# Norms split into two halves of tokens inside their neighbouring stages, and four layers written out, in a fused transformer kernel

**Profile.** How to read it: one execution, slowest core, us unless ns; L and a number is a source line. 1 busy time by engine, 2 the same in 40 slices (tenths; PEclk the granted TensorE clock), 3 DMA queues, 4 the chain that set the end, 5 groups by cost and what they waited for, 6 DMA issues and landing times. The chain is left out here.

```text
span 1559.4 us, 28285 instructions
## 1 busy us (share of the span) xinstructions
PE 1385.5 (89%) x11171; PEld 833.0 (53%) x11171; DVE 929.0 (60%) x2376; ACT 739.8 (47%) x1524; POOL 156.4 (10%) x216
## 2 busy tenths in 40 slices
PE   5799898889999878998899879988689899997998
PEld 4444454556445554544444544445335677774776
DVE  4558465654667645866467645866544577775333
ACT  2468323232378434864368434864233466664121
POOL 1213000200013100322013200312000000000000
PEclk9999999999999999999999999999898899998999
DMA  3100001010000000000000000000010200000000
GB/s 110 73 10 3 1 1 50 32 62 1 1 22 2 1 20 21 3 1 19 1 22 3 0 20 21 2 2 19 1 56 1 111 1 2 1 1 1 1 1 14
DMA packets 5594, 27.74 MB, mean 18 GB/s; under 512 B 672, under 2 KB 3040, under 8 KB 4704
## 3 DMA queue, kind: packets, MB, share of 16 engines
q1 hardware_dynamic: 5472, 25.98, 4.5%
HBM read 25.46 MB, written 0.52 MB: 17 GB/s over the span
## 5 line engine op out<-in xcount | busy, mean ns | idle before, releaser
L652 DVE TENSOR_REDUCE minus_max<-ps 128x2 f16<-128x1024 f32 (+2 forms) x320 | 252.2, 826 | 90.8 <-PE ps L642 90.4
L1000 ACT ACTIVATE scratch<-ps 128x512 f32<-128x512 f32 (+1 forms) x480 | 231.5, 537 | 59.0 <-PE ps L899 52.8
L163 PE MATMUL ps<-pick 128*128 128x512 f16 x546 | 159.7, 401 | 45.5 <-PEq L80 15.5
L973 POOL TENSOR_SCALAR_AFFINE_SELECT scratch<-scratch 128x512 f32<-128x512 f32 x160 | 99.6, 635 | 628.1 <-ACT scratch L1000 628.1
L1146 PEld LDWEIGHTS ps<-weights,hidden 128*128 128x128 f32 x1216 | 144.1, 192 | 28.9 <-issue 24.0
L1146 PE MATMUL ps<-weights,hidden 128*128 128x128 f32 x1216 | 144.5, 275 | 3.9 <-DVE hidden L1199 3.9
L899 PE MATMUL ps<-stacks 32*128 32x512 f16 (+3 forms) x640 | 141.8, 301 | 0.2
L913 PE MATMUL ps<-scratch,stacks 128*32 128x256 f32 (+2 forms) x1600 | 125.4, 395 | 0.0
L1199 DVE TENSOR_TENSOR hidden<-hidden,ps 128x512 f32<-128x512 f32 x88 | 60.3, 687 | 100.7 <-ACT hidden L1179 100.2
L1179 ACT ACTIVATE hidden<-ps 128x512 f32<-128x512 f32 x88 | 52.5, 597 | 141.2 <-PE ps L1125 141.2
L163 PEld LDWEIGHTS ps<-pick 128*128 128x128 f16 x546 | 48.4, 101 | 115.4 <-issue 52.7
(11 more groups left out here) (285 smaller groups left out, 2339.2 us busy)
## 6 DMA issues: line engine op xcount, KB each, us to landing
weights<-in_l3f SPq DMA_DIRECT2D x1, 4184.0 KB, 12.4
weights<-in_l2a SPq DMA_DIRECT2D x5, 707.5 KB, 4.3
weights<-in_l1f SPq DMA_DIRECT2D x1, 3076.0 KB, 10.3
weights<-in_l2b SPq DMA_DIRECT2D x4, 768.5 KB, 4.2
weights<-in_l0f SPq DMA_DIRECT2D x1, 2756.0 KB, 9.2
weights<-in_l3x SPq DMA_DIRECT2D x1, 2126.0 KB, 8.1
weights<-in_l0x SPq DMA_DIRECT2D x1, 2114.0 KB, 9.7
weights<-in_l2f SPq DMA_DIRECT2D x1, 1616.5 KB, 6.6
```

What stands on the lines that cost most here:

```text
L163: core.nc.tensor.matmul(core.ps[:, SPIN_BANK, :] if bank is None else bank, left, right, start=True, stop=True)
L652: return core.nc.vector.tensor_reduce(core.minus_max[:, u % 2, i, first:first + HROWS + 1:HROWS], banks[:, :, 0:(i + 1) * P], AX.X, ALU.ma ...
L973: nc.gpsimd.affine_select(diagonal, diagonal, pattern=[[0, HPC], [1, P]], compare_op=ALU.is_ge, fill=0.0, base=0, channel_multiplier=-1).t ...
L1000: nc.scalar.activation(core.head_probs[:, (u % 2) * HPC + k % HPC, at:at + w], ring_bank(place_of_tile(n))[:, 0:w], ACT.Exp, scale=float(H ...
```

**Starting point.**

| | before |
|---|---|
| time, median of 3 runs (lowest to highest) | 1559.31 us (1558.9 to 1560.41) |
| the profiled execution: its own time, its span | 1561.08 us, 1559.4 us |
| TensorE matmul busy | 1385.5 us, 89%, 11171 instructions |
| VectorE busy | 929.0 us, 60%, 2376 instructions |
| ScalarE busy | 739.8 us, 47%, 1524 instructions |
| mean granted TensorE clock | 0.97 |
| `spin` matmuls (L163), part of the TensorE time | 159.7 us, 546 instructions |
| table loads of ScalarE at `warm` (L151) | 56.5 us, 44 of 1283 ns |

**Reference program.**

```python
def rmsnorm(x, w):
    return x * jax.lax.rsqrt(jnp.mean(x * x, axis=-1, keepdims=True) + EPS) * w

for l in range(N_LAYERS):                       # 4
    h = rmsnorm(x, n1[l])                       # norm 1
    q, k, v = jnp.split(h @ Wqkv[l].T + bqkv[l], 3, axis=-1)
    q = apply_rope(split_heads(q, H), cos, sin)
    k = apply_rope(split_heads(k, H), cos, sin)
    v = split_heads(v, H)
    x = x + merge_heads(sdpa(q, k, v, causal_bias)) @ Wo[l].T + bo[l]
    h2 = rmsnorm(x, n2[l])                      # norm 2
    qc = split_heads(h2 @ Wq_c[l].T, H)
    kc, vc = ...                                # from the 32 memory rows
    x = x + merge_heads(sdpa(qc, kc, vc, cross_bias)) @ Wo_c[l].T
    h3 = rmsnorm(x, n3[l])                      # norm 3
    x = x + jax.nn.silu(h3 @ Wg[l].T) * (h3 @ Wu[l].T) @ Wd[l].T
```

**Patch.** A class `Norm` cuts a norm into pieces (moments, root, scaling, transposes, evacuation), each for one half of the tokens, and the neighbouring stages call the pieces: the first half inside the stage before (`after=`), the second half inside the stage behind (`before=`). It is used for norms 1 and 2 and 3 of the second kind, and between cross-attention and projection of the first kind. The root `1/sqrt(v + eps)` is written as `exp(-0.5 * ln(v + eps))` on ScalarE, here and in the norms that stay stages of their own, in place of a square root on ScalarE and a reciprocal on VectorE. One load by hand of a table that has both functions stands at the start and one behind each feed-forward part with SiLU; the `warm` calls for square root and exponential go. The `Fori` loop becomes a Python loop, so the four layers are four copies of the instructions. The loads of weights start inside the stage before their use and are awaited where they are used.

```diff
+ROOT_TABLES = "natural_log_exp_and_others"
+class Norm:
...
+    def root(self, act, k):
...
+        nc.scalar.activation(core.root[:, columns], core.mean_var[:, columns, 1], ACT.Ln, bias=core.eps_col(self.eps),
+                             scale=1.0 if self.mode == "layer" else 1.0 / P).then_inc(self.logs_ready, 1)
+        act.wait_ge(self.logs_ready, k + 1)
+        nc.scalar.activation(core.rstd[:, columns], core.root[:, columns], ACT.Exp, scale=-0.5).then_inc(self.rstd_ready, 1)
...
+    def turn(self, pe, k):
+        core = self.core
+        for n in self.half(k):
+            self.scaled(pe, n)
+            core.nc.tensor.transpose(core.ps[:, self.banks[k], (n % NTB) * P:(n % NTB + 1) * P], self.target[:, n, :],
+                                     core.consts["ident"]).then_inc(self.turned, 1)
+
+    def take(self, act, k):
...
+        act.wait_ge(self.turned, NTB * (k + 1))
...
+        core.nc.scalar.activation(core.x_t[:, k * S:(k + 1) * S], core.ps[:, self.banks[k], :], ACT.Identity,
+                                  **kw).then_inc(self.turned_out, 1)
+
+    def ready(self, engine, k):
+        engine.wait_ge(self.turned_out, k + 1)
...
 def cross_attention(...):
         @block.tensor
         def _(pe):
             def scores(n):
+                if before is not None and n % NTB == 0:
+                    before.ready(pe, n // NTB)
...
             scores(0)
             scores(1)
+            if before is not None:
+                before.turn(pe, 1)
             for n in range(NT + 2):
...
                     turn(n - 1)
+                if n == NT and after is not None:
+                    after.turn(pe, 0)
 
         @block.scalar
         def _(act):
-            warm(core, ACT.Exp)
+            if before is not None:
+                before.root(act, 1)
+                before.scale_by_scalar(act, 1)
+                before.take(act, 1)
             for n in range(NT + 1):
+                if after is not None and n == NT:
+                    after.root(act, 0)
...
         @block.vector
         def _(dve):
+            if before is not None:
+                before.moments(dve, before.half(1))
+                before.scale_by_vector(dve, 1)
...
 def attention_output(...):
                 last.then_inc(output_ready, 1)
+            if after is not None:
+                after.turn(pe, 0)
...
+            if after is not None:
+                after.root(act, 0)
+                after.scale_by_scalar(act, 0)
+                after.take(act, 0)
...
+                if after is not None and b == 0:
+                    dve.wait_ge(added, 1)
+                    after.moments(dve, after.half(0))
             dve.wait_ge(added, B)
+            if after is not None:
+                after.scale_by_vector(dve, 0)
...
 def feed_forward(...):
                     half = x_t[:, b * S:(b + 1) * S]
+                    if before is not None and n == 1:
+                        before.turn(pe, 1)
+                    if before is not None and c == 0 and h < B:
+                        before.ready(pe, h)
...
         def _(act):
+            if before is not None:
+                before.root(act, 1)
+                before.scale_by_scalar(act, 1)
             if up is not None:
                 warm(core, ACT.Silu)
...
             for n in range(len(halves) * per_half):
+                if before is not None and n == min(1, per_half - 1):
+                    before.take(act, 1)
...
+            if up is not None:
+                nc.scalar.preload_act_table_set(ROOT_TABLES)
+            if after is not None:
+                after.root(act, 0)
+                after.scale_by_scalar(act, 0)
+                after.take(act, 0)
...
-        with nc.Fori(0, L2_LAYERS) as layer:
+        for layer in range(L2_LAYERS):
             w = l2a
+            self_attention(core, extra=loader(l2b, ins["l2b"][layer]),
+                           fold=ContextFold(core, core.ctx_t, w["wk_cross"], w["wv_cross"], w["wq_cross"], w["wo_cross"]))
+            last = layer == L2_LAYERS - 1
             with core.joined():
...
-                attention_output(core, w["wo_t"], z, w["bo"], w["bv"])
-                norm(core, z, xn, x_t, "rms", 1e-6, w["n2"])
-                cross_attention(core, x_t, z, "mask")
-            with core.joined():
-                norm(core, z, xn, x_t, "rms", 1e-6, l2b["n3"])
-
+                load_next = Load(core, l2f, ins["l2f"]) if last else Load(core, l2a, ins["l2a"][layer + 1])
+                second = Norm(core, z, "rms", 1e-6, w["n2"], banks=(7, 3))
+                third = Norm(core, z, "rms", 1e-6, l2b["n3"], squares=range(NT - 1), scalars=(5, 7))
+                attention_output(core, w["wo_t"], z, w["bo"], w["bv"], after=second)
+                cross_attention(core, x_t, z, "mask", before=second, after=third)
+                after = None if last else Norm(core, z, "rms", 1e-6, w["n1"], load=load_next)
                 feed_forward(core, x_t, 1, 4, l2b.tiled("wg"), l2b.tiled("wu"), l2b.tiled("wd"), z, add=True,
...
+                             before=third, after=after, load=load_next)
+                if not last:
+                    project_layer(after, load_next)
```

More of the change, by code:

```diff
@@ L62, in stage, with signals @@
         else:
-            block, signals = self.shared
-            self.shared = block, signals[n_signals:]
-            yield block, signals[:n_signals]
+            yield self.shared[0], self.signals(n_signals)
+    def signals(self, n):
+        block, signals = self.shared
+        assert len(signals) >= n
+        self.shared = block, signals[n:]
+        return signals[:n]
     @contextmanager
@@ new lines, in norm_twice, with _ @@
+def norm_twice(core, first, second):
+    with core.stage(0) as (block, _):
+        @block.vector
+        def _(dve):
+            first.moments(dve, first.half(0))
+            first.moments(dve, first.half(1))
+            for k in range(2):
+                first.scale_by_vector(dve, k)
+                for n in first.half(k):
+                    first.scaled(dve, n)
+                second.moments(dve, second.half(k)) if k == 0 else None
+            second.scale_by_vector(dve, 0)
+        @block.scalar
+        def _(act):
+            first.root(act, 0)
+            first.root(act, 1)
+            second.root(act, 0)
+            second.scale_by_scalar(act, 0)
+            second.take(act, 0)
+        @block.tensor
+        def _(pe):
+            spin(core, 4)
+            pe.wait_ge(first.means_ready, NTB)
+            spin(core, 4)
+            pe.wait_ge(first.means_ready, NT)
+            spin(core, 4)
+            pe.wait_ge(first.scaled_by_vector, NTB)
+            spin(core, 4)
+            pe.wait_ge(first.scaled_by_vector, NT)
+            spin(core, 4)
+            second.turn(pe, 0)
@@ L175, in norm @@
     banks = (0, 0, 0, 0, 1, 1, 2, 2)
-    with core.stage(12) as (block, (stats_ready, means_ready, root_ready, rstd_ready, scaled_by_vector, scaled_by_scalar,
+    with core.stage(12) as (block, (stats_ready, means_ready, logs_ready, rstd_ready, scaled_by_vector, scaled_by_scalar,
                                   shift_ready, turned, landed, turned_out, beside_1, beside_2, *_)):
@@ L233, in _ @@
         def _(act):
-            warm(core, ACT.Sqrt)
-            for half in halves:
+            for k, half in enumerate(halves):
                 columns = slice(half[0], half[-1] + 1)
                 act.wait_ge(means_ready, half[-1] + 1)
-                nc.scalar.activation(core.root[:, columns], core.mean_var[:, columns, 1], ACT.Sqrt, bias=core.eps_col(eps),
-                                     scale=1.0 if mode == "layer" else 1.0 / P).then_inc(root_ready, 1)
+                nc.scalar.activation(core.root[:, columns], core.mean_var[:, columns, 1], ACT.Ln, bias=core.eps_col(eps),
+                                     scale=1.0 if mode == "layer" else 1.0 / P).then_inc(logs_ready, 1)
+                act.wait_ge(logs_ready, k + 1)
+                nc.scalar.activation(core.rstd[:, columns], core.root[:, columns], ACT.Exp, scale=-0.5).then_inc(rstd_ready, 1)
             for k, half in enumerate(halves):
@@ L313, in rms_add @@
     nc = core.nc
-    with core.stage(5) as (block, (means_ready, root_ready, rstd_ready, scaled, added, *_)):
+    with core.stage(5) as (block, (means_ready, logs_ready, rstd_ready, scaled, added, *_)):
         @block.scalar
         def _(act):
-            warm(core, ACT.Sqrt)
             act.wait_ge(means_ready, NT)
-            nc.scalar.activation(core.root[:, :], core.mean_var[:, :, 1], ACT.Sqrt, bias=core.eps_col(eps),
-                                 scale=1.0 / P).then_inc(root_ready, 1)
+            nc.scalar.activation(core.root[:, :], core.mean_var[:, :, 1], ACT.Ln, bias=core.eps_col(eps),
+                                 scale=1.0 / P).then_inc(logs_ready, 1)
+            act.wait_ge(logs_ready, 1)
```

(95 more changed lines are left out.)

115 lines of the change are left out of this document (91 added, 24 removed).

**Predicted.** Around the norms no engine was taken as full; chains of short steps, hidden by TensorE's spins, set the time. Savings at norms 1, 2, 3, first kind, entry, and loads and boundaries summed to 71 us: 1488 us, range 1468 to 1515.

**Effect.** The kernel now needs 3.5% less time.

| | before | after |
|---|---|---|
| time, median | 1559.11 us | 1503.70 us (1502.11 to 1507.58, 4 runs) |
| ratio, 95% interval | | 0.9652, 0.9635 to 0.9670 |
| span of the profiled execution | 1559.4 us | 1501.4 us |

A forecast was written before the change was run, and what follows sets the result against it.

The forecast's parts named there:

- Norm 1 at the loop's return: First projection after each loop return: starts about 1.6 us behind the last addition instead of 12.4; 10.8 us saved three times, 32 us.
- Norm 2: Between self-attention and cross-attention: little cover for the first half, 2.5 us saved per layer, 10 us over four layers.
- both ways in which that could happen: Norm 2: TensorE without spins may restart at half clock; VectorE and ScalarE get norm pieces in stages they already limit.
- Norm 3: Ahead of the feed-forward's gate: matmul starts at once but waits about 1.4 us for half 1; 4.4 us saved, 18 in all.
- First kind: The norm of the first kind, between its cross-attention and projection: 5 us saved.
- entry: The entry into the layers: 3 us saved.
- Table loads and block boundaries: ScalarE table loads and block boundaries that go with the change: 3 us saved.
- The strongest way to a slower time: Logarithm and exponential in different tables: two 1.283 us loads per half's root, about 1640 us; chance of slower 0.05.

**Why the prediction was right in its mechanism and too high in its sum.**

The prediction said 1488 us, 1468 to 1515; the kernel took 1503.7 us against 1559.1 us. The main cause of the measured gain is the one it named: the norms' chains of short steps left the path. By the traces that gave 28.6 us at the three returns of the loop and 17.0 us at the four norms 3, most of the 55.4 us. Of the 16 us that the sum was too high, norm 2 makes 9.8 us and norm 1 makes 3.8 us.

Runs tell three parts apart. With the loop alone written out the kernel took 1539.1 us, 18.0 us less than the kernel before, which took 1557.1 us when measured beside it. With the roots by logarithm and exponential added it took 1534.2 us, 5.0 us less again. The remaining 30.5 us, down to the changed kernel, are the halved norms together with the merged blocks and the earlier loads of weights, which no run separates. The largest piece of these is norm 3: with it alone put back as a stage of its own the changed kernel took 1518.7 us, 15 us more.

- **Norm 1 at the loop's return, 10.8 us expected three times: 9.5 us.** The gap fell from 12.39 to 1.36 us as expected (1.6). Some 6.2 us of the 9.5 us came with the loop alone written out (gap 6.20 us), and 3.3 us with the halving on top. What failed is the silent assumption that the projection keeps its length: it went from 27.73 to 29.25 us, because the transposes of half 1 and the wait for their evacuation stand between its products, with all further matmuls behind them in TensorE's queue. With those transposes moved ahead of the key products the projection took 28.15 us, and TensorE no longer stopped there.
- **Norm 2, 2.5 us expected four times: nothing.** This is the step that failed outright. With norm 2 put back as a whole stage the kernel took 1504.5 us, the same. The gap fell by 2.66 us and the cross-attention grew by 2.53 us. The prediction had named both ways in which that could happen, TensorE at its lower clock once its spins are gone and the norm's pieces on ScalarE and VectorE, and priced neither. Runs that moved one piece price them. With the order as changed the cross-attention took 27.61 us at the low clock and, in the kernel whose projection alone was reordered, 25.92 us at the full one. With the evacuation moved behind the first exponential it took 26.4 to 26.5 us at the low clock and 25.27 us at the full one. So ScalarE's order is worth 0.65 us at the full clock and 1.1 to 1.2 us at the low one, and the low clock 1.7 us with the one order and 1.1 to 1.3 us with the other: the two overlap and do not simply add. With both out of the way the stage is 0.19 us above the kernel before, which is what the pieces of norm 3 cost in it (25.28 us with norm 2 as a whole stage), and gap and cross-attention together are 2.47 us shorter than with norm 2 whole. The predicted 2.5 us was there to be had, but the changed kernel did not get it in any layer.
- **Norm 3, 4.4 us expected four times: 4.1 to 4.3 us.** The gap of 5.82 us went to nothing and the feed-forward grew by 1.7 to 1.9 us for the wait on half 1. This term was right since here the growth of the next stage was counted.
- **First kind 5 us, entry 3 us: about 2.8 and 1.4 us.** From the first matmul of the first kind's cross-attention to the last of its projection 59.66 us became 56.89; at the entry the gap fell by 2.9 us and the projection grew by 1.5. The same omission: what the next stage takes on was not counted.
- **Table loads and block boundaries, 3 us: 5.0 us** for the roots and their table loads alone, by the run that added them to the written-out loop; what the merged blocks gave, no run shows. The strongest way to a slower time that the prediction named, logarithm and exponential in different tables with two loads of 1.283 us at each root, did not come: 15 loads are left of 45, for 50 roots (it had reckoned with some 60). The Trainium skill ("ScalarE: Activation LUTs", section "Table sets: the hidden batching unit") lists one set that holds both, with one load for a logarithm followed by an exponential. The trace agrees: no load stands between the two, 0.33 us apart in the halved norms.

With these sizes the terms (28.6, 0.2, 17.0, 2.8, 1.4 and 5.0 us, the first five over all layers from the two traces, the last from the runs) make 55 us. That they meet the measured 55.4 us so closely is partly luck: the two traces lie 58.0 us apart, 1.7 us of it in a self-attention of the first kind whose instructions for TensorE are the same, and some of the 5.0 us lies in the gaps too (0.43 us ahead of the first kind's projection).

**What to carry to other kernels.**

Cutting a stage that only waits into halves inside its neighbours moves its gap off the path, but the pieces then stand in the engines' lists of instructions, where one that waits holds up what stands behind it (here an exponential behind an evacuation that waited 3.49 us). For each piece ask what is queued behind it and what it waits for, and place a piece that waits for another engine behind the first work of its own stage, or early enough that the wait runs beside other work. Price the growth of the receiving stage together with the gap: here a gap that shrank by 2.66 us bought nothing. And a loop around a long body can pay at each return, here some 6 us at each of three; ask the trace for idle time that nothing releases and for the clock behind it.

**What the runs showed of the hardware.**

- A return of the hardware loop left TensorE without issue for 4.8 to 5.1 us, and the next 5 us of matmuls ran at the granted clock of 0.50, the lower level; written out, the same place showed 1.30 us of idle time and a granted clock of 1.00. The Trainium skill ("Runtime: NRT & Kernel Launch", section "Instruction fetch mechanics") says that a taken branch to code outside the fetched window stalls the engine for a fetch. The traces agree in that the stall goes with the loop; that it is a fetch no run here shows by itself.
- In the kernel with the later evacuation the same instructions ran at a granted clock of 0.64 in the first layer and 1.00 in the second, though TensorE had waited alike ahead of them (gaps of 3.33 and 3.34 us). The cross-attention took 26.37 and 25.27 us. Which layers were hit changed from kernel to kernel. With norm 2 put back as a whole stage, and with it the spins in the gap, the granted clock was 1.00 in all four layers; spins put back into the halved norm were not tried, so what decides it stays open.
- The first kind's self-attention took 67.6 or 69.2 us in different kernels with the same code in that stage, so a stage difference of that size in a single trace proves nothing. Its mean granted clock was 1.00 in every trace with 67.6 us and 0.98 in every trace with 69.2 us.
